# Spreading normalisations, bias sums and copies over engines in a two-layer cross-attention kernel

### What is the reference?

```python
def _cma(x1, x2, ...):                      # twice: a with ctx_512, v with fside
    x1n = _ln(x1, ln1_g, ln1_b); x2n = _ln(x2, ln2_g, ln2_b)
    q = x1n @ Wq + bq; k = x2n @ Wk + bk; v = x2n @ Wv + bv
    attn = softmax(einsum('bqe,bke->bqk', q, k) * scale)
    return einsum('bqk,bke->bqe', attn, v) @ Wo + bo
output = out_a + out_v + text
x = _ln(output, ln_g, ln_b) @ fc_W + fc_b + output
# second layer
Q = x @ Wq + bq; K = key @ Wk + bk; V = key @ Wv + bv
x = x + softmax(einsum('bqh,bkh->bqk', Q, K) * scale) @ V @ Wo + bo
```

### Which lines change?

VectorE normalises x of all four groups, instead of the first alone. Three dot products of weight rows with bias rows, which VectorE did with a fused instruction, become elementwise products on GpSimd (`weighted`), which ScalarE sums with an accumulating copy. The remainders of F and of the first W move from VectorE to GpSimd. Normalisations of the contexts, copies of turned tiles and the normalisation of one group of probabilities go to ScalarE or VectorE by group. All loads but x of group 0 are issued on one queue, in a new order: x of group 1 ahead of the key weights, and the second layer's key weights and the turned weights last. The order of the instructions on each engine and the bank tables are new, and some semaphores are merged or split by group. One GpSimd operation gets an added 0.0 (`scale_fc`).

```diff
-B1_BANK, M_BANK, W1_BANK, C1_BANK, WR_BANK, MEAN_BANK, BIAS_BANK = 1, 4, 7, 2, 7, 0, 1
-K_BANK = (0, 3)
-A_BANK = (2, 5)
-AT_BANK = (4, 7)
...
+B1_BANK, M_BANK, W1_BANK, C1_BANK, WR_BANK, MEAN_BANK, BIAS_BANK = 0, 6, 0, 0, 5, 7, 3
+K_BANK = (1, 3)
+A_BANK = (4, 5)
+AT_BANK = (6, 2)
...
             sp.dma_start(col[:], cols).then_inc(cols_loaded, 16)
-            sp.dma_start(X[0][:].rearrange("p b d -> p (b d)"), x[0]).then_inc(x_loaded[0], 16)
+            sp.dma_start(X[1][:].rearrange("p b d -> p (b d)"), x[1]).then_inc(x_loaded[1], 16)
+            sp.dma_start(Wk[0][:], wk[0]).then_inc(Wk_loaded[0], 16)
             sp.dma_start(Wk[1][:], wk[1]).then_inc(Wk_loaded[1], 16)
-            sp.dma_start(X[1][:].rearrange("p b d -> p (b d)"), x[1]).then_inc(x_loaded[1], 16)
             sp.dma_start(YV[0][:].rearrange("p b a d -> p (b a d)"), yv[0]).then_inc(yv_loaded[0], 16)
+            sp.dma_start(WqT[0][:].rearrange("p e d -> p (e d)"), wqT[0]).then_inc(WqT_loaded[0], 16)
+            sp.dma_start(WqT[1][:].rearrange("p e d -> p (e d)"), wqT[1]).then_inc(WqT_loaded[1], 16)
+            sp.dma_start(X[2][:].rearrange("p b d -> p (b d)"), x[2]).then_inc(x_loaded[2], 16)
+            sp.dma_start(value_w[0][:], values_w[0]).then_inc(value_w_loaded[0], 16)
             sp.dma_start(YV[1][:].rearrange("p b a d -> p (b a d)"), yv[1]).then_inc(yv_loaded[1], 16)
-            sp.dma_start(X[2][:].rearrange("p b d -> p (b d)"), x[2]).then_inc(x_loaded[2], 16)
             sp.dma_start(YV[2][:].rearrange("p b a d -> p (b a d)"), yv[2]).then_inc(yv_loaded[2], 16)
             sp.dma_start(X[3][:].rearrange("p b d -> p (b d)"), x[3]).then_inc(x_loaded[3], 16)
             sp.dma_start(YV[3][:].rearrange("p b a d -> p (b a d)"), yv[3]).then_inc(yv_loaded[3], 16)
-            sp.dma_start(value_w[0][:], values_w[0]).then_inc(value_w_loaded[0], 16)
-            sp.dma_start(key_w1[:], layer1_keys_w).then_inc(layer1_key_w_loaded, 16)
             sp.dma_start(value_w[1][:], values_w[1]).then_inc(value_w_loaded[1], 16)
             sp.dma_start(fcW[:].rearrange("p c d -> p (c d)"), fc_w).then_inc(fc_loaded, 16)
             sp.dma_start(row[:].rearrange("p r d -> p (r d)"), rows.partition_broadcast(128)).then_inc(rows_loaded, 16)
+            sp.dma_start(value_w1[:], layer1_values_w).then_inc(value_w_loaded[2], 16)
+            sp.dma_start(Y1T[:].rearrange("p b k -> p (b k)"), y1T).then_inc(y1T_loaded, 16)
+            sp.dma_start(key_w1[:], layer1_keys_w).then_inc(layer1_key_w_loaded, 16)
             sp.dma_start(turned[:].rearrange("p c d -> p (c d)"), turned_w).then_inc(turned_loaded, 16)
-            sp.dma_start(Y1T[:].rearrange("p b k -> p (b k)"), y1T).then_inc(y1T_loaded, 16)
-            sp.dma_start(value_w1[:], layer1_values_w).then_inc(value_w_loaded[2], 16)
...
-            def norm_x(g):
-                before_scalars(x_rooted, g + 1)
-                for b in range(PER):
-                    last = pool.tensor_scalar(xn[g][:, b, :], X[g][:, b, :], mv[g][:, b, 0:1], rstd[g][:, b:b + 1],
-                                              ALU.subtract, ALU.mult)
-                last.then_inc(x_normed[g], 1)
             def norm_probs(g):
                 pool.wait_ge(sum_inverted, g + 1)
-                pool.tensor_tensor(prob[g][:], prob[g][:], on_rows(ri[g][:], 4), ALU.mult).then_inc(prob_normed, 1)
+                pool.tensor_tensor(prob[g][:], prob[g][:], on_rows(ri[g][:], 4), ALU.mult).then_inc(prob_normed[g], 1)
+            def weigh(k, mat, vector, ready):
+                pool.tensor_tensor(weighted[:, k, :, :], mat, twice(vector), ALU.mult).then_inc(ready, 1)
+            def mul_mean():
+                pool.wait_ge(rows_loaded, 16)
+                pool.wait_ge(turned_loaded, 16)
+                weigh(0, turned[:, CQ:2 * CQ, :], row[:, LNG_ROW, :], mean_weighted)
+            def mul_b0():
+                pool.wait_ge(rows_loaded, 16)
+                pool.wait_ge(turned_loaded, 16)
+                weigh(1, turned[:, 0:CQ, :], row[:, BV1_ROW, :], b0_weighted)
...
+            def low_F():
+                pool.wait_ge(Fhi_made, 1)
+                pool.tensor_tensor(Flo[:], Ff[:], Fhi[:].bitcast(F32), ALU.subtract).then_inc(F_ready, 1)
+            def low_W(a):
+                pool.wait_ge(Whi_made[a], 1)
+                pool.tensor_tensor(Wlo[:, a, :], Wf[:], Whi[:, a, :].bitcast(F32), ALU.subtract).then_inc(W_ready, 1)
...
             repeat_b1()
             root_x(0)
             root_x(1)
-            norm_x(1)
             root_yv(0)
             shift_yv(0)
             root_x(2)
-            norm_x(2)
             root_yv(1)
             shift_yv(1)
             root_x(3)
-            norm_x(3)
             root_yv(2)
             shift_yv(2)
+            sum_bo()
             root_yv(3)
             shift_yv(3)
-            scale_fc()
             norm_probs(0)
-            repeat_biases()
+            mul_mean()
+            mul_b0()
             repeat_mean()
             norm_probs(1)
-            sum_bo()
-            norm_probs(2)
+            scale_fc()
+            mul_bf()
+            low_W(0)
+            repeat_key_bias()
             norm_probs(3)
-            repeat_key_bias()
+            repeat_biases()
+            low_F()
+            root_out(0)
+            root_out(1)
             bias_o(0)
             bias_o(1)
-            root_out(0)
-            root_out(1)
             bias_o(2)
             bias_o(3)
...
+            def add_up(k, dst, ready, scale):
+                for d in range(CQ):
+                    last = act.activation(weighted[:, k, d, :], weighted[:, k, d, :], ACT.Copy, scale=scale,
+                                          accum_out=dst[:, d:d + 1])
+                last.then_inc(ready, 1)
+            def average_F():
+                act.wait_ge(mean_weighted, 1)
+                add_up(0, mean_col, mean_found, -1.0 / DQ)
+            def acc_b0():
+                act.wait_ge(b0_weighted, 1)
+                add_up(1, sums[:, 0:CQ], b0_summed, 1.0)
...
+            def norm_fside(g):
+                act.wait_ge(yv_shifted, g + 1)
+                for b in range(PER):
+                    j = 2 * b + 1
+                    last = act.activation(yvn[g][:, b, 1, :], YV[g][:, b, 1, :], ACT.Identity,
+                                          bias=shift[g][:, j:j + 1], scale=rstd[g][:, PER + j:PER + j + 1])
+                last.then_inc(fside_normed[g], 1)
+            def norm_probs(g):
+                act.wait_ge(sum_inverted, g + 1)
+                for j in range(4):
+                    last = act.activation(prob[g][:, j, :], prob[g][:, j, :], ACT.Copy, scale=ri[g][:, j:j + 1])
+                last.then_inc(prob_normed[g], 1)
...
-            act.dma_start(Wk[0][:], wk[0]).then_inc(Wk_loaded[0], 16)
-            act.dma_start(WqT[0][:].rearrange("p e d -> p (e d)"), wqT[0]).then_inc(WqT_loaded[0], 16)
-            act.dma_start(WqT[1][:].rearrange("p e d -> p (e d)"), wqT[1]).then_inc(WqT_loaded[1], 16)
+            act.dma_start(X[0][:].rearrange("p b d -> p (b d)"), x[0]).then_inc(x_loaded[0], 16)
             warm_exp()
+            copy_xT(0)
             copy_keys(0)
+            copy_keys(1)
             copy_A(0)
-            copy_keys(1)
             copy_A(1)
-            copy_xT(0)
+            norm_fside(0)
+            norm_ctx(0)
             copy_xT(1)
-            norm_ctx(0)
-            copy_yvT(0)
+            copy_values(0)
             copy_xT(2)
             copy_t(0)
+            copy_t(1)
+            copy_values(1)
             norm_ctx(1)
-            copy_t(1)
+            copy_yvT(0)
+            copy_t(2)
+            copy_xT(3)
             copy_yvT(1)
+            norm_ctx(2)
             exps(0)
-            norm_ctx(2)
-            copy_xT(3)
-            copy_t(2)
-            norm_ctx(3)
             copy_yvT(2)
+            norm_fside(3)
             exps(1)
-            copy_yvT(3)
-            copy_t(3)
-            copy_values(0)
-            copy_probT(0)
+            average_F()
             exps(2)
-            copy_values(1)
             exps(3)
             high_W(1)
+            high_W(0)
             high_ctx(0)
-            copy_probT(1)
-            high_W(0)
+            high_ctx(1)
             copy_M()
+            high_M()
+            norm_probs(2)
+            acc_b0()
+            acc_bf()
             copy_probT(2)
-            high_ctx(1)
-            copy_biases()
-            high_M()
             copy_probT(3)
-            high_F()
+            high_o(0)
+            high_o(1)
             high_ctx(2)
             high_ctx(3)
-            high_o(0)
-            high_o(1)
+            high_F()
+            copy_biases()
             high_o(2)
             high_o(3)
             high_x1(0)
             high_x1(1)
             copy_t1(0)
+            copy_W1()
             copy_t1(1)
             high_x1(2)
+            exps1(0, 0)
             high_x1(3)
-            exps1(0, 0)
```

(323 more changed lines are left out.)

116 lines of the change are left out of this document (54 added, 62 removed).

### Where does the old version spend its time?

One profiled execution on the slowest core, in us unless ns is written; L12 is line 12 of the kernel. 1 busy time (PEld: TensorE's weight loads), 2 busy tenths in 40 slices (PEclk: granted clock), 3 DMA queues, 4 the chain that ended last, 5 costly groups with the idle time before them and its releaser, 6 DMA issues.

```text
span 75.4 us, 1445 instructions; the slowest of 8 cores (72.4 to 75.4 us)
## 1 busy us (share of the span) xinstructions
PE 63.7 (85%) x452; PEld 57.7 (77%) x452; DVE 51.8 (69%) x194; ACT 39.6 (53%) x119; POOL 34.1 (45%) x52
## 2 busy tenths in 40 slices
PE   4998388699488989599999999999999999999400
PEld 4994366577467957599899999999999979987200
DVE  0406389959469459946597999999899990792700
ACT  0730135051497799989986565032052587975000
POOL 5401107998989999457570674375042000000000
PEclk9999999999999999999999999999999999999999
DMA  0989999999997000000000000000000000007160
GB/s 3 231 195 309 302 282 313 305 328 277 278 347 256 8 0 0 4 0 0 0 9 0 0 0 0 0 4 0 9 0 4 0 0 0 0 0 274 63 220 9
DMA packets 4136, 7.59 MB, mean 101 GB/s; under 512 B 544, under 2 KB 1824, under 8 KB 4128
## 3 DMA queue, kind: packets, MB, share of 16 engines
q1 hardware_dynamic: 3696, 6.83, 29.4%
q10 hardware_dynamic: 432, 0.66, 3.4%
HBM read 6.44 MB, written 1.05 MB: 99 GB/s over the span
## 4 chain that ended last, share of the span: by engine, by line
PE 52%; POOL 24%; DMA 9%; DVE 4%; issue 3%; SPq 1%; POOLq 0%; DVEq 0%
POOL xn L320 10%; DMA Wk<-in_wk 9%; PE bank L601 7%; PE bank L594 7%; PE bank L596 6%; PE bank L595 6%; POOL rstd L303 5%; PE bank L744 5%; PE bank L804 3%; POOL Fg L344 3%; POOL rstd L299 3%; PE bank L798 3%; PE bank L737 3%; PE bank L772 3%; PE bank L787 3%
## 5 line engine op out<-in xcount | busy, mean ns | idle before, releaser
L391 ACT ACTIVATE hi<-bank 128x512 fp32r<-128x512 f32 x8 | 4.5, 598 | 8.7 <-PE bank L772 4.6
L601 PE MATMUL bank<-xT,A 128*128 128x256 f32 x32 | 8.1, 389 | 0.6 <-ACT xT L391 0.6
L320 POOL TENSOR_SCALAR xn<-X,mv,rstd 128x256 f32<-128x256 f32 x6 | 7.3, 1220 | 0.6 <-POOL rstd L299 0.6
L351 POOL TENSOR_TENSOR X<-O,bias_row 128x512 f32<-128x512 f32 x4 | 5.4, 1364 | 4.6 <-DVE O L1083 4.6
L601 PEld LDWEIGHTS bank<-xT,A 128*128 128x128 f32 x32 | 5.6, 190 | 1.9 <-issue 1.2
L608 PE MATMUL bank<-zeros 128*128 128x128 f32 x32 | 6.0, 345 | 1.0 <-POOL zeros L275 1.0
L608 PEld LDWEIGHTS bank<-zeros 128*128 128x128 f32 x32 | 5.6, 258 | 1.0 <-POOL zeros L275 1.0
L299 POOL TENSOR_TENSOR rstd<-wide_var,nhalf 128x2 f32<-128x2 f32 x4 | 2.9, 714 | 7.1 <-DVE wide_var L1032 7.1
L476 ACT ACTIVATE prob<-bank,nmax 128x128 f32<-128x128 f32 x16 | 5.7, 387 | 0.2 <-DVE nmax L1069 0.2
L326 POOL TENSOR_TENSOR prob<-prob,ri 128x512 f32<-128x512 f32 x4 | 4.3, 1069 | 2.2 <-DVE ri L1074 2.2
L922 DVE TENSOR_TENSOR lo<-bank,hi 128x512 fp32r<-128x512 f32 x8 | 5.2, 682 | 0.0
(11 more groups left out here) (146 smaller groups left out, 197.3 us busy)
## 6 DMA issues: line engine op xcount, KB each, us to landing
X<-in_x SPq DMA_DIRECT2D x4, 256.0 KB, 7.7
YV<-in_yv SPq DMA_DIRECT2D x4, 256.0 KB, 8.1
value_w<-in_values_w SPq DMA_DIRECT2D x2, 384.0 KB, 9.7
out<-X SPq DMA_DIRECT2D x3, 256.0 KB, 2.2
row<-in_rows SPq DMA_DIRECT2D x1, 640.0 KB, 11.7
WqT<-in_wqT ACTq DMA_DIRECT2D x2, 257.0 KB, 6.1
turned<-in_turned_w SPq DMA_DIRECT2D x1, 512.0 KB, 12.8
Y1T<-in_y1T SPq DMA_DIRECT2D x1, 512.0 KB, 14.0
```

Of the source, the lines that this page charges most:

```text
L320: last = pool.tensor_scalar(xn[g][:, b, :], X[g][:, b, :], mv[g][:, b, 0:1], rstd[g][:, b:b + 1], ALU.subtract, ALU.mult)
L351: pool.tensor_tensor(X1[g][:, :, 0:DQ], O[g][:], twice(bias_row[:]), ALU.add).then_inc(o_biased, 1)
L391: act.activation(dst, src, ACT.Copy, scale=scale).then_inc(s, 1)
L601: last = pe.matmul(dst, lhsT, rhs, start=(k == 0), stop=(k == len(terms) - 1))
```

### How long did it take before?

| | us |
|---|---|
| median of 3 runs | 77.37 |
| lowest and highest | 76.52, 78.48 |
| the profiled execution's own time | 77.15 |
| its span, slowest core (7) | 75.4 |
| PE, PEld busy | 63.7, 57.7 |
| VectorE (DVE) busy | 51.8 |
| ScalarE (ACT) busy | 39.6 |
| GpSimd (POOL) busy | 34.1 |
| DMA | 7.59 MB, loads until slice 13 of 40 |

### Faster or slower?

Run time went down by 4.4%.

The changed kernel takes 73.70 us (median of 4 runs, 73.17 to 73.88) beside 77.27 us (4 runs, 76.52 to 78.48): a ratio of 0.9556, with a 95% interval of 0.9504 to 0.9608. The prediction was 74.4 us. Executions in which one die falls behind the other at a lower clock, or that take over 1.5% more than the quickest of their kernel, are left out of the ratios here and of the distances in the table of the experiments.

A forecast was written before the change was run, and what follows sets the result against it. The prediction took GpSimd's chain of waits to bound the first 31 us, with TensorE full from 40 us: 4.3 us idle less 1 us gives 3.3 us, less about 0.3 us, so 77.4 less 3.0 is 74.4 us, range 72.2 to 77.3 us.

The forecast's parts named there:

- TensorE's idle time in the front is the prize: TensorE, 8.6 to 31 us: its idle time of 4.3 us is what can be won.
- the 9.5 us leaving GpSimd's chain: GpSimd, first 31 us: 7.3 us of x normalisations and 2.23 us of fc scaling leave; not itself the gain.
- Of it 3.3 us come back: TensorE, 8.6 to 31 us: of 4.3 us idle, 1 us stays for the later weights, giving 3.3 us.
- Taking the x normalisations and the fc scaling off GpSimd is what frees the front: First 31 us: the chain of waits runs through GpSimd's x normalisations (7.3 us) and fc scaling (2.23 us); both leave it.
- VectorE takes the new work in its idle time, 1 to 2 us more busy, and gives back 0.3 us in its full middle: VectorE: six more normalisations cost 2.5 us where it idles; busy 1 to 2 us higher overall; fuller middle loses about 0.3 us.
- Bias products and sums stay off the end: Bias products on GpSimd and sums on ScalarE should not reach the kernel's end; no size given.
- The weights behind x delay the first queries by 1 to 2 us, of which 1 us stays: Load queue: key and query weights behind x delay first queries 1 to 2 us; transposes of x fill a part.
- The other side, new copies on VectorE opening gaps: From 40 us: late VectorE copies and GpSimd remainders open TensorE gaps of 3 us or more; 77.6 us, no separate chance.
- the two moves that the prediction leaned on: Taking the x normalisations (7.3 us) and the scaling of the fc weights (2.23 us) out of GpSimd's chain in the front.

### Why was the prediction right on the time and only partly on the cause?

The prediction gave 74.4 us for the changed kernel, in a range of 72.2 to 77.3 us, and it took 73.70 us. The main cause of the gain: TensorE is kept fed in the first 31 us, by the work that was moved off GpSimd and VectorE together with orders of all engines written for it. From 16 to 31 us TensorE's busy time on the eight cores rose from 12.0 to 12.7 us with 75 to 80 matmuls to 14.5 to 15.0 us with 101 to 105 matmuls; the last matmul on core 7 ends 3.9 us earlier and the time is 3.6 us less. From 40 to 50 us TensorE was full before and after. Moving the work alone does not make it: with the x normalisations, the bias dots and the fc scaling moved as in the change but nearly all else in the old orders, the kernel took 78.82 us beside 77.23 us. That the new orders make the difference is concluded from this and from what undoing single parts did; they were not run without the moved work.

- **TensorE's idle time in the front is the prize.** Right. The prediction counted 4.3 us idle on core 7 from 8.6 to 31 us and said that the 9.5 us leaving GpSimd's chain would not be the gain.
- **Of it 3.3 us come back.** Right in the mean, not on the core that it was read from. From 8 to 31 us the idle time fell by 2.6 to 3.5 us on the eight cores, 3.2 us in the mean; on core 7 from 8.6 us on it fell from 4.3 to 2.3 us, 2.0 us. Idle time also leaves something out. A matmul of 128 columns is shown as 272 to 277 ns busy, while in a full run of them one follows another every 111 ns (eight in 0.89 us), so short bursts with gaps between look fuller than they are. Behind the first key product there were 16 matmuls on zeros on core 7, and now there are 6; in all there are 34 for 32, most of them now ahead of it.
- **Taking the x normalisations and the fc scaling off GpSimd is what frees the front.** This step failed as the whole cause. With only the normalisations moved to VectorE, the kernel before took 76.75 us beside 77.71 us, a ratio of 0.985 and so about 1.2 us of the 3.6 us. Behind them stood VectorE's statistics, the roots of the contexts, the fc scaling (2.23 us) and the probabilities, in that order. With only the fc scaling shortened from 2.23 to 0.95 us it took 77.85 beside 77.71 us: TensorE waited 1.1 us for the biases instead, which VectorE's dots held. In the changed kernel the normalisations are nevertheless needed: put back on GpSimd, they made TensorE wait 1.6 to 3.1 us for x, and the four executions took 0.6 to 2.6 us more than the changed kernel would there.
- **VectorE takes the new work in its idle time, 1 to 2 us more busy, and gives back 0.3 us in its full middle.** It got 0.7 us more busy (52.5 us for 51.8 us), and from 40 to 50 us it was 9.2 us busy for 9.5 us; TensorE's matmuls there stayed at 89, so nothing was given back. That the bias dots left VectorE is a condition for it: with them back on VectorE the changed kernel took 76.44 us, 2.7 to 3.0 us more.
- **Bias products and sums stay off the end.** Right in the new orders. In the old ones ScalarE, full from 31 to 40 us, held them up and TensorE stood for 1.5 us.
- **The weights behind x delay the first queries by 1 to 2 us, of which 1 us stays.** The first queries on core 7 start at 13.9 us for 12.5 us, 1.4 us later, and the wait for the weights is 1.6 us; on the other cores it is 0 to 0.9 us. But nothing is won by the old loads in the changed kernel: the wait for the weights goes, waits for VectorE of 0.2 to 2.8 us for the first key product and of 1.6 us for x come, and the four executions took from 0.1 us less to 1.7 us more.
- **The other side, new copies on VectorE opening gaps.** Did not come. Four of the copies given back to ScalarE cost about 1.1 us, with 0.2 to 2.1 us possible.

So the number was met with the right place and about the right size of the gain, but the two moves that the prediction leaned on were not enough for it, and that the rest of the change made up for them was in part luck. The parts are not shares of a sum: the normalisations moved in the old orders give 1.2 us, and with the dots and the fc scaling beside them the old orders lose 1.6 us.

A part of what undoing costs is TensorE's clock. With the dots back on VectorE, core 2 and core 5 have the same waits of 0.4 and 0.5 us near 42 us; core 2 keeps the full clock (2.4 GHz) and spans 70.7 us, core 5 gets half of it (1.2 GHz) from 44 to 47 us, issues 20 matmuls there for 35, and spans 73.6 us. Core 1, at full clock too, spans 72.8 us after a late start, so the clock is not all of that distance. In the profiled execution of the changed kernel, core 7 has no idle stretch of TensorE between 17.2 and 57 us, and the clock is 1.00 on all eight cores from 8 to 60 us. The section "Part 1: The HAM clock gate" of the page "TensorE: Matmul & The Clock Gate" of the Trainium skill says that idle time takes the array to half its clock. The trace agrees on the level, 0.50 behind an idle time; that cores with the same waits part is what these runs show beside it.

What stays open: how much the new orders would give without any moved work was not tried, since the bank tables and the orders hang together; why the part of the time outside the span varies by 1.2 us; and how much of the lost clock, when a part is undone, belongs to the kernel. The costs of undoing are small against their spread and rest on one to four executions each.

### What carries over to other kernels?

Read the idle time of the bottleneck engine for the size of a gain, but ask of every wait which one stands right behind it: a link taken out of a chain is worth only the distance to the next, here 1.2 us of a 7.3 us item and 0 of a 1.3 us one. When work is moved to another engine, write that engine's order anew and look where it is full; three of the moves in nearly the old orders made this kernel 1.6 us slower. Read all cores before a gain is sized: the idle time won in the front was 2.6 us on one core and 3.5 us on another. A short stall of TensorE can cost more than its length, as a core that falls to half clock behind it can set the time of all.

### What did the runs show of the hardware?

- A GpSimd product with a per-partition scalar over 256 columns takes 1.12 us as multiply alone and 0.47 us as multiply and add of 0.0; subtract and multiply, the form of the normalisations, takes 1.22 us. VectorE takes 0.41 us for the last. The section "Performance versus the Vector engine" of the page "GPSIMD Engine Reference" of the Trainium skill has GpSimd 1.96 times slower than VectorE for an add of two fp32 tensors, 2048 elements long. For these forms the runs have 3.0 times (1.22 for 0.41 us) for subtract and multiply, and the multiply and add stands at only 1.15 times that (0.47 for 0.41 us); one changed operation in the form made 2.4 times (1.12 for 0.47 us) on the same engine.
- Behind the waits of 0.4 and 0.5 us near 42 us in the kernel with the dots back on VectorE, TensorE's clock fell to 0.50 on cores 0, 5 and 6 and stayed at 1.00 from 43 to 47 us on the other five, which had the same waits.
- On ScalarE an accumulating copy over 256 columns with its read follows the one before it after 0.40 us, about as long as VectorE's fused product and sum (0.35 to 0.41 us), which needs no GpSimd product ahead of it.
